# Routing of a graph network's expert layer: pipelined groups, an inverse permutation in place of a scatter, and a larger matmul share of the first sort

**Profile.** One profiled execution on the slowest core, in us unless ns is written; L12 is line 12 of the kernel. 1 busy time (PEld: TensorE's weight loads), 2 busy tenths in 40 slices (PEclk: granted clock), 3 DMA queues, 4 the chain that ended last, 5 costly groups with the idle time before them and its releaser, 6 DMA issues.

```text
span 2944.8 us, 48712 instructions
## 1 busy us (share of the span) xinstructions
PE 2241.6 (76%) x12729; PEld 1538.1 (52%) x12730; DVE 1818.1 (62%) x4076; ACT 1363.7 (46%) x2800; POOL 1389.8 (47%) x1533
## 2 busy tenths in 40 slices
PE   0088977677776333999468885888888799999998
PEld 0044434334333232666256664666666567777776
DVE  3989988888888771444549997666666632212212
ACT  0076646666666200222366663555555433433433
POOL 1277757777777234000668885777777500000000
PEclk9999989999999556999765555888888799999999
DMA  2056005443333202221621111333333400000000
GB/s 65 0 229 233 1 22 161 145 127 100 97 99 101 30 32 105 62 62 57 197 71 47 47 47 38 107 106 107 106 106 107 82 1 9 0 9 9 0 9 8
DMA packets 119190, 216.50 MB, mean 74 GB/s; under 512 B 31050, under 2 KB 79840, under 8 KB 115680
## 3 DMA queue, kind: packets, MB, share of 16 engines
q0 software_dynamic: 51904, 123.31, 15.4%
q1 hardware_dynamic: 67232, 92.62, 9.4%
HBM read 160.58 MB, written 55.26 MB: 73 GB/s over the span
## 4 chain that ended last, share of the span: by engine, by line
PE 32%; POOL 24%; DVE 21%; issue 14%; DVEq 4%; DMA 3%; ACT 1%; SPq 1%; ACTq 0%; POOLq 0%
POOL arena L604 13%; PE banks L927 12%; PE banks L955 6%; DVE work L1578 5%; POOL arena L652 5%; DVE X L1699 4%; PE banks L880 4%; PE banks L865 3%; POOL routed_nodes L637 2%; DVE work L1686 2%; POOL arena L662 2%; PE banks L767 1%; DVE work L1577 1%; POOL work L604 1%; DVE work L1530 1%
## 5 line engine op out<-in xcount | busy, mean ns | idle before, releaser
L604 POOL DMA_INDIRECT work<-relation_table,idx x416 | 396.7, 954 | 167.3 <-issue 137.8
L604 POOL DMA_INDIRECT arena<-gat_table,idx x416 | 394.2, 948 | 149.7 <-issue 126.0
L782 PE MATMUL banks<-work 128*128 128x416 f16 x1624 | 342.2, 355 | 156.2 <-DVE work L1578 152.3
L1212 ACT ACTIVATE work<-iota_tile,early 128x416 f16<-128x416 f16 x378 | 238.7, 632 | 236.7 <-PE banks L782 226.7
L1298 ACT ACTIVATE arena<-banks,bn_t,bn_s 128x320 f32<-128x320 f32 x320 | 196.3, 616 | 313.3 <-PE banks L927 313.0
L782 PEld LDWEIGHTS banks<-work 128*128 128x128 f16 x1624 | 127.5, 100 | 363.6 <-DVE work L1578 204.3
L1076 PE MATMUL banks<-arena 128*128 128x260 f32 x832 | 298.4, 502 | 24.7 <-DVE work L2097 16.9
L616 POOL DMA_INDIRECT sorted_edges<-early x224 | 224.5, 1002 | 178.4 <-DVE early L1554 107.7
L1973 DVE SCALAR_TENSOR_TENSOR X<-banks,wf,X 128x256 f32 (+1 forms) x200 | 88.9, 480 | 350.0 <-PE banks L955 350.0
L1578 DVE SCALAR_TENSOR_TENSOR work<-banks,early 128x256 f16<-128x256 f32 (+1 forms) x560 | 301.5, 593 | 0.0
L2018 DVE TENSOR_REDUCE work<-banks 128x1024 f32 (+1 forms) x208 | 247.4, 1216 | 13.2 <-PE banks L1036 11.8
(11 more groups left out here) (308 smaller groups left out, 3912.6 us busy)
## 6 DMA issues: line engine op xcount, KB each, us to landing
relation_table<-work SPq DMA_DIRECT2D x25, 1024.0 KB, 3.9
work<-column_rows SPq DMA_DIRECT2D x104, 128.0 KB, 2.9
arena<-in_L_ffn_W_dram SPq DMA_DIRECT2D x16, 512.0 KB, 5.0
routed_nodes<-work SPq DMA_DIRECT2D x29, 256.0 KB, 3.0
work<-routed_nodes SPq DMA_DIRECT2D x58, 128.0 KB, 2.0
routed_outputs<-work SPq DMA_DIRECT2D x58, 128.0 KB, 1.7
work<-relation_table,idx POOLq DMA_INDIRECT x416
arena<-gat_table,idx POOLq DMA_INDIRECT x416, 2.8
```

Of the source, the lines that this page charges most:

```text
L604: pool.indirect_dma_start(dest[c][u], None, table, bass.IndirectOffsetOnAxis(ap=idx[:, at:at + 1], axis=0)).then_inc(arrived[c], 16)
L782: mm = pe.matmul(bank[at + f][:, 0:T], slot_oh[u][:, f * P:(f + 1) * P], tile_oh[u], start=(first and u == 0), stop=(last and u == 3))
L1212: step.done(act.activation(away[u - 1], iota_tile[:, :], ACT.Abs, scale=-1.0, bias=tiles[:, ds(j * 4 + u, 1)]))
```

**Timings so far.**

- time, median of three: 2948.65 us (2944.47 to 2948.89)
- the profiled execution: its time, its span: 2946.52 us, 2944.8 us
- busy share PE, DVE, ACT, POOL: 76%, 62%, 46%, 47%
- mean granted TensorE clock: 0.855 of full
- granted clock, 985 to 1145 us (routing): 0.50
- granted clock, 1180 to 1400 us (experts), PE busy there: 1.00, 217.89 of 220 us

**Task.**

```python
x = x + rgcn(layernorm(x), ...)            # 50000 edges, 3125 nodes, 256 features, 8 relations
x = x + moe(layernorm(x))                  # below
x = x + gat(layernorm(x), ...)             # the same edges, grouped by source
x = x + dense_experts(layernorm(x))        # 8 experts, all of them for every node

def moe(x, gamma, beta, Wr, br, W1, b1, W2, b2):     # E = 8, K = 2, D = 256, H = 512
    mu, var = mean(x), mean((x - mu) ** 2)
    xn = (x - mu) * rsqrt(var + EPS) * gamma + beta   # a second normalization
    top_vals, top_idx = top_k(xn @ Wr + br, 2)
    w = softmax(top_vals)
    y = 0
    for e in range(E):                                # w_e is zero where e is not one of the two
        y = y + (gelu(xn @ W1[e] + b1[e]) @ W2[e] + b2[e]) * w_e
    return y
```

**Patch.**

- The per-tile bucket numbers of both sorts come from a matmul over 24 partitions in place of comparisons and a sum on one partition; the places of the first sort are summed over buckets by halving additions.
- KS goes from 168 to 184, so 208 columns are scattered.
- The routing runs by groups of five tiles, with the two normalizations of different groups interleaved; gamma and beta are applied on ScalarE as each group's turned copy leaves PSUM, and again when an expert tile's turned copy does.
- The normalized rows are stored to DRAM by node. The places are inverted by 50 one-hot matmuls into a list of node numbers, and one indirect gather for each expert tile reads its rows. The 50 scatters, the zeroing of their target and the loads of expert tiles go.
- Eight steps of the edge features (`row_bit`) and `column_tiles` move from ahead of the experts into the first expert rounds; TensorE's round loop is unrolled.

```diff
-    KS = 168
+    XR = 3
+    KS = 184
...
             for b in range(2):
-                sp.wait_ge(sc_done[b], 16 * SC * scatters)
+                sp.wait_ge(sc_done[b], 16 * SS * scatters)
...
-            sp.wait_ge(rx_in, 16 * 2 * NT)
+            for g in range(NG):
+                sp.wait_ge(xn_ok, g + 1)
+                sp.dma_start(rows_x[g * GC:(g + 1) * GC, :].rearrange("(t p) d -> p t d", p=P),
+                             XN3[:, g * GT:(g + 1) * GT, :]).then_inc(xn_out, 16)
+            sp.wait_ge(xn_out, 16 * NG)
+            sp.wait_ge(xn_tr, NG)
             sp.dma_start(b1_b, b10...).then_inc(bias_in, 16)
-            for b in range(2):
-                sp.dma_start(xt[b], routed_x[b * P:(b + 1) * P, :]).then_inc(xt_in[b], 16)
...
# gpsimd
-            pool.wait_ge(xn_ok, NG)
-            pool.wait_ge(place_ok, 1)
-            for t in range(NT):
-                for k in range(2):
-                    pool.indirect_dma_start(routed_x, bass.IndirectOffsetOnAxis(ap=place_x[:, k, t:t + 1], axis=0),
-                                            XN_all[:, t * D:(t + 1) * D], None).then_inc(rx_in, 16)
+            pool.wait_ge(xn_out, 16 * NG)
+            pool.wait_ge(inv_ok, 1)
+            for i in range(TE):
+                if i >= XR:
+                    pool.wait_ge(xt_tr, i - XR + 1)
+                pool.indirect_dma_start(xt[i % XR], None, rows_x,
+                                        bass.IndirectOffsetOnAxis(ap=idx_x[:, i:i + 1], axis=0)
+                                        ).then_inc(xt_in[i % XR], 16)
...
# tensor
+            def buckets_mm(w):
+                pe.wait_ge(starts_step, 4 * w + 1)
+                pe.matmul(bank[6][0:NB - 1, 300:301], totals[0:1, 4, 1:NB], ones[0:1, 0:1], start=True, stop=True
+                          ).then_inc(starts_step, 1)
+                pe.wait_ge(starts_step, 4 * w + 3)
+                pe.matmul(bank[4][0:1, 0:T], ones[0:NB - 1, 0:1], begun, start=True, stop=True
+                          ).then_inc(starts_step, 1)
...
             totals_mm(1)
+            pe.wait_ge(masks_step, 3)
+            buckets_mm(0)
...
             table(0, relations, lambda: totals_mm(2))
+            buckets_mm(1)
...
             totals_mm(3)
+            for c in range(2 * NT):
+                pe.wait_ge(inv_oh, c + 1)
+                pe.matmul(bank[7][:, 0:TE], inv_soh[c % 4], inv_toh[:, c, :], start=(c == 0),
+                          stop=(c == 2 * NT - 1)).then_inc(inv_mm, 1)
...
-            with pe.Fori(1, ER - 1) as j:
+            for j in range(1, ER - 1):
                 expert_round(j, False)
...
# scalar
+            def scaled_rows(gg, first_bank):
+                act.wait_ge(xn_tr, gg + 1)
+                for k, a, b in ((0, 0, 512), (0, 512, GC), (1, GC, 1024), (1, 1024, KD * GC)):
+                    at = first_bank * 512 + a
+                    cp = act.activation(xnT[:, a:b], banks[:, at:at + b - a], ACT.Identity,
+                                        bias=beta_c[:, k:k + 1], scale=gamma_c[:, k:k + 1])
+                cp.then_inc(xnT_ok, 1)
...
+            group_root(0, first_turn(0))
+            group_root(1, first_turn(1))
             act.wait_ge(cols_out, 32)
-            with act.Fori(0, NT) as i:
-                act.activation(XN_all[:, ds(i * D, D)], X[:, ds(i * D, D)], ACT.Identity, ...).then_inc(x1_ok, 1)
-            roots(3)
+            normal_rows(0, first_turn(0), X3, x1_ok)
+            normal_rows(1, first_turn(1), X3, x1_ok)
             for g in range(NG):
+                group_root(g, second_turn(g))
+                if g + 2 < NG:
+                    group_root(g + 2, first_turn(g + 2))
                 if g:
-                    act.wait_ge(logit_ok, g)
-                turned_rows(g, 3 * (g % 2))
+                    if g > 1:
+                        act.wait_ge(logit_ok, g - 1)
+                    scaled_rows(g - 1, 3 * ((g - 1) % 2))
+                normal_rows(g, second_turn(g), XN3, xn_ok)
+                if g + 2 < NG:
+                    normal_rows(g + 2, first_turn(g + 2), X3, x1_ok)
...
# vector
-                step.done(dve.tensor_reduce(bucket_f, onehot_b.rearrange("p (b c) -> p c b", c=EC), AX, ALU.add))
+                if w == 0:
+                    for half in (12, 6, 3, 1):
+                        step.done(dve.tensor_tensor(onehot_b[:, 0:half * EC], onehot_b[:, 0:half * EC],
+                                                    onehot_b[:, half * EC:2 * half * EC], ALU.add))
+                        step.settle()
...
-                bucket_of_tiles(T, NB, arena[0:1, 0:T * (NB - 1)], arena[0:1, T * NB:T * NB + T],
-                                bucket_row[w][:, 0:T])
+                dve.memset(pause[:, 1:2], 0.0).then_inc(starts_step, 1)
+                dve.wait_ge(starts_step, 4 * w + 2)
+                step.done(dve.tensor_copy(start_col, bank[6][0:NB - 1, 300:301]))
+                step.settle()
+                dve.tensor_scalar(begun, iota_tile[0:NB - 1, 0:T], start_col, None, ALU.is_ge).then_inc(starts_step, 1)
+                dve.wait_ge(starts_step, 4 * w + 4)
+                step.done(dve.tensor_copy(bucket_row[w][:, 0:T], bank[4][0:1, 0:T]))
+                step.settle()
...
+            for g in range(NG):
+                dve.wait_ge(x1_ok, g + 1)
+                group_stats(g, XN3)
+                if g + 2 < NG:
+                    group_stats(g + 2, X3)
+                group_scales(g, second_turn(g))
+                if g + 2 < NG:
+                    group_scales(g + 2, first_turn(g + 2))
+                if g >= 2:
+                    choose(g - 2)
             choose(NG - 2)
             choose(NG - 1)
...
+            step.done(dve.tensor_tensor(inv_toh, iota_tile[:, 0:TE].unsqueeze(1).to_broadcast([P, 2 * NT, TE]),
+                                        inv_tile..., ALU.is_equal))
+            for c in range(2 * NT):
+                if c >= 4:
+                    dve.wait_ge(inv_mm, c - 3)
+                dve.tensor_scalar(inv_soh[c % 4], iota_p[:, :], inv_slot[:, c // NT, c % NT:c % NT + 1],
+                                  inv_id[:, c % NT:c % NT + 1], ALU.is_equal, ALU.mult).then_inc(inv_oh, 1)
+            dve.wait_ge(inv_mm, 2 * NT)
+            dve.tensor_copy(idx_x[:, :], bank[7][:, 0:TE]).then_inc(inv_ok, 1)
...
-            with dve.Fori(1, ER - 1) as j:
+            for k in range(8):
+                expert_round(1 + k, False)
+                row_bit(k)
+            column_tiles()
+            with dve.Fori(9, ER - 1) as j:
                 expert_round(j, False)
```

More of the change, by code:

```diff
@@ L82, in program @@
     SC = 7
+    SS = 8
     EC = 4 * SC * -(-E // (4 * SC * P))
@@ L109, in program @@
     sorted0 = nc.dram_tensor("sorted_edges", (P * T + P * EC, 2), I32, kind="Internal").ap()
-    routed_x = nc.dram_tensor("routed_nodes", (TE * P, D), F32, kind="Internal").ap()
+    rows_x = nc.dram_tensor("node_rows", (NT * P, D), F32, kind="Internal").ap()
     routed_y = nc.dram_tensor("routed_outputs", (TE * P, D), F32, kind="Internal").ap()
@@ L116, in sb, with first_turn, second_turn @@
             return ctx.enter_context(nc.sbuf_tensor(name, shape, dt))
+        def first_turn(g):
+            return 2 + g if g < 2 else 2 * g + 1
+        def second_turn(g):
+            return 4 + 2 * g if g < NG - 1 else 2 * NG + 1
         def sem(name):
@@ L177, in program @@
         tiles_i = sb("tiles_i", [P, 2, NB], I32)
[L178 to L183, removed]
+        bc = sb("bc", [P, 2 * D + 2 * NX])
+        al_b = bc[:, 0:D]
+        ar_b = bc[:, D:2 * D]
+        br_b = [bc[:, 2 * D:2 * D + NX], bc[:, 2 * D + NX:2 * D + 2 * NX]]
         par = sb("par", [P, 192])
+        gamma_c = par[:, P + 32:P + 34]
+        beta_c = par[:, P + 34:P + 36]
         bn_s = sb("bn_s", [P, 2, 2 * NX])
@@ L192, in program @@
         place_x = sb("place_x", [P, 2, NT], I32)
+        idx_x = idx0[:, 0:TE]
         expert_row = sb("expert_row", [1, TE + 2], I32)
@@ L234, in program @@
         wordf1 = wk(2560 + 2 * T, T)
-        row_a = work[0:1, 7424:7424 + 4 * D + 2 * NX]
+        row_a = work[0:1, 7424:7424 + 2 * D + 2 * NX]
         par_a = wk(8480, P)
-        par_b = work[0:32, 8608:8608 + P]
+        par_b = work[0:32 + 2 * KD, 8608:8608 + P]
         SP0 = 3 * NX * KD * D
@@ L276, in program @@
         hot_count = wk(10280, NX * NT)
+        inv_i = [wk(10480 + a * 2 * NT, 2 * NT).bitcast(I32).rearrange("p (k t) -> p k t", k=2) for a in range(2)]
+        inv_slot, inv_tile = [wk(10480 + a * 2 * NT, 2 * NT).rearrange("p (k t) -> p k t", k=2) for a in (2, 3)]
+        inv_id = wk(10480 + 8 * NT, NT)
+        inv_toh = wk(5120, 2 * NT * TE).rearrange("p (c t) -> p c t", t=TE)
+        inv_soh = [wk(8192 + a * P, P) for a in range(4)]
         b1_b = wk(0, NX * H0)
-        xt = [wk(6400 + b * D, D) for b in range(2)]
+        xt = [wk(4096 + b * D, D) for b in range(XR)]
         xT = [wk(6912 + b * D, D) for b in range(2)]
@@ L285, in program @@
```

(158 more changed lines are left out.)

**Forecast.** Two stretches were taken to lie on the path: keys to first gather (net gain 16 us) and the routing (net gain 40 us). 2948.65 - 16 - 40 gives about 2893 us, range 2870 to 2916.

**Effect.** The kernel now needs 1.6% less time.

The changed kernel takes 2899.95 us (2898.62 to 2903.07), where the kernel before takes 2948.06 us beside it: 0.984 of the time before, 95% interval 0.9829 to 0.9852, or 48 us less. The profiled executions have spans of 2898.0 and 2944.8 us; the landmarks in the table tell where the 47 us between them lie.

What follows compares the result with a forecast made beforehand.

Steps and rivals of the forecast that it cites:

- faster keys start the sort by matmuls near 228 us: Keys to first gather: keys end about 25 us earlier, so the sort by matmuls begins near 228 us, not 259.
- 16 more columns cost 15 us: Sort by matmuls: 168 columns took until about 414 us, 0.92 us each; 16 more give back 15 us.
- a gain of 16 us: Stretch from the keys to the first gather: net gain of 16 us.
- by groups the places come 12 us earlier: Routing: working by groups brings the places some 12 us earlier.
- an inversion of 29 us: Routing: the inversion takes about 29 us, by one-hot operations of about 0.4 us on each of two engines.
- 16 us of a first gather: Routing, after the inversion: a first gather of about 16 us, under the edge features that are left.
- the first bias comes 55 us earlier: Routing: with groups, and inversion and gather replacing scatter and loads, the first expert's bias comes 55 us earlier.
- the 80 that the prediction states: Routing before the change: 80 us of the 167 passed from the first scatter (1071) on.
- a row bit in an expert round holds TensorE for 1.5 to 2 us, eight of them 15 us: Expert rounds: a row bit costs about 3 us; 1.5 to 2 us is charged for each of eight, 15 us in all.
- the row bits were hidden under the scatters: Routing before the change: row bits were hidden under the scatters; now they lie between expert rounds that TensorE fills.
- the kernel is slower, 2990 us: Inversion and groups chain semaphore round trips at half clock, expert tiles wait 2 us per gather: about 2990 us; slower 0.04.

**Why the prediction held, and which of its steps did not.**

The prediction was 2893 us with a range of 2870 to 2916; the kernel takes 2948 us before and 2900 after, so 48 us of the 56 that were said came. The main cause is the inverse permutation that replaces the 50 scatters: with the scatters, their zeroing and the loads of expert tiles put back, and nothing else, the changed kernel took 2938.0 us, so this part is worth 36 to 38 us. The second cause is the faster keys: with VectorE's bucket numbers and place sums as before, and the columns at 184, it took 2931.3 us, so they are worth 29 to 31 us at that size, of which the larger matmul share takes about 15 back. By the landmarks of the two traces 16.2 us are gained up to the first statistics of the routing, 47.1 from there to the first bias, 19.0 lost in the experts and 2.5 gained behind them, 46.8 us in all. The 47.1 us are more than the inverse permutation alone, because the scatters before the change were also held up for 9 us by work on VectorE beside them, which the change moved into the experts.

- **Said: faster keys start the sort by matmuls near 228 us, 16 more columns cost 15 us, a gain of 16 us. Right, within 2 us.** VectorE's two operations of 10.55 us each on one partition were on the path. The matmul round trip that replaced them took 3.1 us the first time (114.78 to 117.84), the sort began at 227.93 us, the first gather came 14.4 us earlier and the routing 16.2. The charge for the columns was right in size: with the old keys and 184 columns the first gather came at 443.63 us, where it came at 427.79 with 168. It was worked out from the end of the scatters, 414 us, read as the end of the columns; those ended at 417.23, 0.94 us each and not 0.92, which changes nothing. What the prediction did not see is that beside the faster keys 168 columns gain nothing either: the scatters then end last, and the first gather came at 414.26 us against 413.42. The size of the share is a balance, and the new keys moved it.

- **Said: by groups the places come 12 us earlier. Wrong.** From the first statistics to the last choice of experts it took 68.3 us before and 68.7 us after. Work left VectorE, but the groups did not overlap. ScalarE's program puts the scaled copy of one group, which waits for the gate matmuls of the group before it, ahead of the next group's normalization, which the next transposes need. Transposes 2.4, gate matmuls 4.1, scaled copy 2.1 and normalization 2.5 us came one after the other, 11.14 us a group. With these two calls swapped the stretch took 55.7 us, an early group 7.7 us, and the kernel 2888.1 us. The prediction counted the work that each engine would have, and not the order in which the engines release one another.

- **Said: scatters and loads give way to an inversion of 29 us and 16 us of a first gather, and with the groups the first bias comes 55 us earlier. The two terms are right, the sum is 8 us too large.** The first bias came 47.1 us earlier, counted from the first statistics of the routing. The inversion took 25 us (1054.96 to 1080.2 us), and 15 more passed to the first bias. What is missing from the 55 are the groups' 12 us, less the 5 by which these two terms were too large. One reading behind the sum is wrong: from the first scatter to the first bias it took 87.5 us before the change (1070.81 to 1158.33), not the 80 that the prediction states. The 55 us follow only from the larger figure (87.5 - 45 + 12); with 80 the sum would have been 47, and that this is what came is chance.

- **Said: a row bit in an expert round holds TensorE for 1.5 to 2 us, eight of them 15 us. The total was close, in part by luck.** The experts took 250.9 us before and 269.9 after. With the bits and the column tiles ahead of the experts they took 252.5 us, so 17 of the 19 us are theirs. In seven rounds a bit held TensorE 1.23 to 1.54 us, less than charged, 9.2 us together. The column tiles, which the sum left out, held it together with the last bit for 5.65 us. Behind that gap TensorE's granted clock stood at half, 1.2 GHz, and eight matmuls took 3.77 us where they take 1.99.

- **Said: the row bits were hidden under the scatters. Not quite.** Beside them a scatter took 1.98 us, where it takes 0.96; with the scatters put back and bits and column tiles elsewhere the 50 scatters went out in 62.9 us, where they took 72.0. So before the change they cost 9 us. The Trainium skill, "SBUF — State Buffer", section "SBUF: two separate sides", says that while VectorE runs certain operations GpSimd is locked out of a port pair that they share and can't write the descriptors of its DMAs. The trace agrees for GpSimd: in the expert rounds too a gather beside a bit took 2.59 us, against 0.95 without. VectorE was not held up: the longest operation of a bit took 1.33 us beside the scatters and 1.35 us with GpSimd all but idle. Whether these operations are of the kind that the page means, no run here shows.

- **Said: the kernel is slower, 2990 us, if inversion and groups run as round trips at half the clock and the expert tiles wait for their gathers. Half of it came.** The prediction gives no sum for that time. The groups did run as a chain of round trips at half the clock (0.50 from 975 to 1081 us, as in the routing before the change), but that cost the expected gain and no more. The gathers of expert tiles held nothing up: with bits and column tiles ahead of the experts, the experts ran within 2 us of their old length.

What stays open: with 168 columns and the new keys the kernel took 2904.5 us, and the 95% intervals of its ratio and the changed kernel's overlap, so which size is better is not settled. In its trace the routing began 3.1 us later than in the changed kernel, though the first gather was only 0.8 us later. Most of the difference is there at once: GpSimd's second gather came at 417.31 us against 414.79, behind 1.98 us of idle time where the changed kernel has 0.30, and the first sum began 2.4 us later. What held that gather the trace does not show.

**What to carry to other kernels.**

When a stage is cut into groups to be pipelined, write down for one group which call releases which on every engine, in program order. If one engine's list waits for a later stage of an older group ahead of an earlier stage of a newer one, the groups can run as a ring; here the gain was nil, and reordering two calls in that list gave 12 to 13 us. Where two engines share a sort or a scan, speeding up what feeds one of them moves the best split, so size and feed are to be judged together. Work of VectorE that lies in the shadow of indirect DMAs on GpSimd need not be free, as it cost 9 us here: compare the DMA's issue time with and without it.

**What was not expected of the hardware.**

Indirect DMAs of GpSimd took 1.98 us beside VectorE's integer to bf16 operations of 1.1 to 1.4 us, and 0.96 us without; in the experts 2.59 against 0.95. Beside an addition of two tensors with a bf16 result (1.97 us, 128x416) a scatter took 1.50 us and ended 0.35 us after it. VectorE's integer operations took as long either way (1.33 and 1.35 us for the longest). And behind one gap of 5.65 us on a TensorE that was otherwise busy the granted clock was 0.50, where it had been 1.00, for the next 5 us (1191.7 to 1196.6), and 0.99 after, so that the gap cost more than its length. The same eight matmuls took 3.77 or 3.78 us behind a gap of 5.5 to 5.65 us in the four other runs that have the column tiles in the expert rounds.
